# Folding the value and output weights in 64-row matmuls on both halves of the rows

**Trace summary.** The page is one execution under the profiler, slowest core; times in us unless marked ns, Lnnn a source line. Parts: engine busy times, 40 slices in busy tenths (PEclk is TensorE's granted clock), DMA queues, the critical chain, the costliest instruction groups (busy, mean ns, idle before and its releaser), DMA issues.

```text
span 581.9 us, 11762 instructions; the slowest of 8 cores (575.0 to 581.9 us)
## 1 busy us (share of the span) xinstructions
PE 506.4 (87%) x3982; PEld 378.2 (65%) x3982; DVE 441.5 (76%) x968; ACT 401.4 (69%) x771; POOL 254.7 (44%) x232
## 2 busy tenths in 40 slices
PE   4899999667989889889889889889889889889774
PEld 3466665345677677677677677677677677677763
DVE  5555574577688888888889889889889889879612
ACT  1637674235677877877877877877877878877654
POOL 6000000044574474475475475475475465465400
PEclk9999999877899999999999999999999999999976
DMA  6935443000001000101000220003000100000000
GB/s 167 183 98 145 100 149 115 1 0 0 12 1 50 26 1 1 45 4 66 10 1 1 48 74 1 3 25 94 2 1 2 37 1 2 2 2 1 2 1 14
DMA packets 22246, 21.62 MB, mean 37 GB/s; under 512 B 7470, under 2 KB 19372, under 8 KB 21292
## 3 DMA queue, kind: packets, MB, share of 16 engines
q1 hardware_dynamic: 21756, 20.41, 13.6%
q10 hardware_dynamic: 432, 0.46, 0.4%
HBM read 20.67 MB, written 0.20 MB: 36 GB/s over the span
## 4 chain that ended last, share of the span: by engine, by line
DVE 35%; PE 35%; issue 18%; ACT 4%; SPq 3%; DMA 3%; DVEq 1%; POOL 1%; ACTq 0%; POOLq 0%
PE ps L368 5%; PE ps L618 5%; DVE arena L1133 4%; PE ps L459 4%; PE ps L561 4%; DVE small L1157 4%; PE ps L511 4%; DVE small L1122 3%; PE ps L638 3%; PE ps L443 3%; DVE arena L1073 3%; DMA arena<-const_own_mask 3%; DVE small L1150 2%; DVE arena L1083 2%; DVE arena L1196 2%
## 5 line engine op out<-in xcount | busy, mean ns | idle before, releaser
L368 PE MATMUL ps<-ident,arena 128*128 128x128 f32 x588 | 94.4, 292 | 41.0 <-DVE arena L1133 20.3
L368 PEld LDWEIGHTS ps<-ident,arena 128*128 128x128 f32 x588 | 68.7, 146 | 71.2 <-DVE arena L1133 23.9
L1310 POOL TENSOR_TENSOR arena<-arena,small 128x512 f32<-128x512 f32 x40 | 41.8, 1045 | 138.4 <-DVE small L1150 138.4
L511 PE MATMUL ps<-wqk,arena 128*128 128x512 f32 x160 | 86.6, 637 | 5.9 <-issue 4.5
L597 PEld LDWEIGHTS ps<-arena,wvo 128*128 128x128 f32 x640 | 76.1, 195 | 8.7 <-issue 8.6
L597 PE MATMUL ps<-arena,wvo 128*128 128x128 f32 x640 | 76.3, 279 | 0.0
L1303 POOL TENSOR_TENSOR arena<-arena,small 128x512 f32<-128x512 f32 x40 | 50.0, 1271 | 23.8 <-DVE small L1115 23.8
L1282 POOL TENSOR_TENSOR arena<-tabb,scl 128x256 f32<-128x256 f32 x20 | 14.6, 733 | 103.1 <-PE ps L368 103.1
L1296 POOL TENSOR_TENSOR arena<-arena 128x512 f32<-128x512 f32 x40 | 50.8, 1270 | 15.7 <-DVE arena L1083 15.7
L561 PEld LDWEIGHTS ps<-KT,QTz 128*64 128x64 f32 x1280 | 41.9, 140 | 20.7 <-issue 16.8
L819 ACT ACTIVATE QTz<-ps 64x512 f32<-64x512 f32 x80 | 47.3, 591 | 5.6 <-PE ps L368 4.7
(11 more groups left out here) (135 smaller groups left out, 1007.1 us busy)
## 6 DMA issues: line engine op xcount, KB each, us to landing
wqk<-in_L_ffn_Wqkv SPq DMA_DIRECT2D x6, 1024.0 KB, 5.2
arena<-values_by_channel SPq DMA_DIRECT2D x4, 512.0 KB, 6.2
arena<-in_L_ffn_Wo SPq DMA_DIRECT2D x8, 256.0 KB, 7.8
w1b<-in_L_ffn_W SPq DMA_DIRECT2D x6, 341.0 KB, 3.0
arena<-const_own_mask SPq DMA_DIRECT2D x1, 1216.0 KB, 16.6
arena<-in_L_attn_x SPq DMA_DIRECT2D x4, 256.0 KB, 7.6
tabb<-values_by_channel SPq DMA_DIRECT2D x2, 512.0 KB, 8.6
wqk<-in_L_ffn_Wo SPq DMA_DIRECT2D x4, 256.0 KB, 9.9
```

The lines of the kernel that those rows point to most:

```text
L368: return nc.tensor.transpose(o, i, ident[0:n, 0:n])
L511: return mm(o, xs[e % 2][:, W:], wqk[:, w:w + 512], start=True, stop=True)
L1310: G.tensor_tensor(s_, s_, smax[:, 8 * h:8 * h + 8][:, :, None].broadcast_to([P, H // 2, NK]), ALU.subtract).then_inc(S["g_sub%d" % h], 1)
```

**Old kernel.**

| | before |
|---|---|
| median of 3 runs (lowest to highest) | 581.12 us (580.33 to 583.09) |
| profiled execution, span of the slowest core | 581.9 us |
| spans of the 8 cores | 575.0 to 581.9 us |
| TensorE busy / weight loads | 506.4 us (87%) / 378.2 us (65%) |
| VectorE / ScalarE / GpSimd busy | 441.5 / 401.4 / 254.7 us |
| TensorE busy from 50 to 70 us | 20.00 of 20.00 us |
| ScalarE / VectorE busy from 50 to 70 us | 14.25 / 11.22 us |

**Computes.**

```python
qkv = x @ Wqkv                                   # [n, 128] @ [128, 3 * 1024]
q, k, v = jnp.split(qkv, 3, -1)                  # 16 heads of 64 channels
...
out = local_attention(q, k, v)
out = out.transpose(0, 2, 1, 3).reshape(b, n, INNER)
return out @ Wo                                  # [n, 1024] @ [1024, 128]
```

**Change tried.** A unit becomes half a layer, so there are 12 instead of 24. Each head has a matmul of its own with 64 rows and 128 columns: the even head of a pair on rows 0 to 63 into bank 6, the odd one on rows 64 to 127 into bank 7. One ScalarE copy of 128 x 1024 elements reads both banks and writes the heads in their order. `Wo` is loaded by one transfer a layer, not two, into a tile of 1024 columns without the zeros, and the clearing of these tiles by GpSimd goes. Both banks belong to each unit, so a unit waits for the copy of the one just before it, where it waited for the one before that. The own-token buffer `x2n` is moved to the end of the arena.

```diff
-FOLD = [(_l, _i) for _l in range(L) for _i in range(4)]
+FOLD = [(_l, _i) for _l in range(L) for _i in range(2)]
...
-        wo_st = [buf(2048), buf(2048), wqk[:, 2048:4096]]
-        before = off[0]
-        x2n = buf(OWN).rearrange("p (t d) -> p t d", t=OT)
+        wo_st = [buf(1024), buf(1024), wqk[:, 2048:3072]]
+        before = 190 * P - OWN
+        assert off[0] <= before
+        x2n = arena[:, before:].rearrange("p (t d) -> p t d", t=OT)
...
-                pairs = wo_st[st].rearrange("p (a r d) -> p a r d", a=PR, r=2)
-                heads = wo[l].rearrange("(a r p) d -> r p a d", a=PR, r=2)
-                for r in range(2):
-                    sp.dma_start(pairs[DH * r:DH * r + DH, :, r, :], heads[r]).then_inc(s_wst[st], 16)
-
-            sp.wait_ge(g_fold, 1)
+                sp.dma_start(wo_st[st].rearrange("p (a d) -> p a d", a=PR), wo[l].rearrange("(a p) d -> p a d", a=PR))\
+                    .then_inc(s_wst[st], 16)
+
...
-                o = bank(6 + u % 2)
-                if u >= 2:
-                    pe.wait_ge(a_f, u - 1)
-                pe.wait_ge(s_wst[l % STAGE], 48 * (l // STAGE + 1))
-                for p in range(2):
-                    a = 2 * i + p
-                    last = mm(o[:, 256 * p:256 * p + 256], wv_st[l % STAGE][:, P * a:P * a + P],
-                              wo_st[l % STAGE][:, 256 * a:256 * a + 256], start=True, stop=True)
+                if u >= 1:
+                    pe.wait_ge(a_f, u)
+                pe.wait_ge(s_wst[l % STAGE], 32 * (l // STAGE + 1))
+                for p in range(PR // 2):
+                    a = P * (PR // 2 * i + p)
+                    for r in range(2):
+                        rows = slice(DH * r, DH * r + DH)
+                        last = mm(bank(6 + r)[:, P * p:P * p + P], wv_st[l % STAGE][rows, a:a + P],
+                                  wo_st[l % STAGE][rows, a:a + P], start=True, stop=True)
...
-                A(wvo[:, 2048 * l + 512 * i:2048 * l + 512 * i + 512], bank(6 + u % 2), ACT.Copy).then_inc(a_f, 1)
+                o = 2048 * l + 1024 * i
+                A(wvo[:, o:o + 1024].rearrange("p (a r d) -> p r a d", a=PR // 2, r=2),
+                  ps[:, 6 * BANK:8 * BANK].rearrange("p (r a d) -> p r a d", r=2, a=PR // 2), ACT.Copy).then_inc(a_f, 1)
...
-            for st in range(STAGE):
-                last = G.memset(wo_st[st], 0.0)
-            last.then_inc(g_fold, 1)
```

More of the change, by code:

```diff
@@ L243, in program @@
         t_q, t_k, t_v, a_qk, v_v = sem("t_q"), sem("t_k"), sem("t_v"), sem("a_qk"), sem("v_v")
-        g_fold, t_f, a_f = sem("g_fold"), sem("t_f"), sem("a_f")
+        t_f, a_f = sem("t_f"), sem("a_f")
         t_s, v_nm, a_e = sem("t_s"), sem("v_nm"), sem("a_e")
@@ L313, in _ @@
             for l in range(STAGE, L):
-                sp.wait_ge(t_f, FOLD.index((l - STAGE, 3)) + 1)
+                sp.wait_ge(t_f, FOLD.index((l - STAGE, 1)) + 1)
                 fold_weights(l)
```

**Predicted.** TensorE was taken to bound the chunk stage: 9.2 us saved, less some 2 us of wait and about 1 us for ScalarE, the mask up to 1 us earlier, ends it some 6.5 us earlier, giving 574.5 us (569.5 to 580).

**Effect.** Run time went down by 1.0%.

| | before | after |
|---|---|---|
| median (lowest to highest), runs | 581.43 us (580.33 to 583.09), 4 | 576.14 us (575.49 to 576.85), 4 |
| ratio to before, 95% interval | | 0.990 (0.9875 to 0.9924) |
| spans of the 8 cores, median of them | 575.0 to 581.9, 577.9 us | 571.0 to 573.6, 572.3 us |
| first score starts, median of the cores | 31.95 us | 31.37 us |
| chunk stage, from the first score to the first own score | 49.96 us on 5 cores, 50.57, 50.58 and 50.76 on the cores whose mask came late | 45.50 to 45.52 us on all 8 |

The change makes the kernel 5.3 us faster. The chunk stage is the stretch in which TensorE makes the global attention's scores, with the folds between them.

What follows compares the result with a forecast made beforehand.

Steps and rivals of the forecast that it cites:

- TensorE bounds the chunk stage, and the fold's 24 units take 20.6 us of it.: Chunk stage: TensorE alternates 1.72 us of scores and 0.86 us of fold without a gap; 24 x 0.86 = 20.6 us.
- 64-row matmuls on alternating halves of the rows overlap.: Fold matmuls: 64-row ones of 256 columns cost 0.22 us each, where a 128-row one of that width costs 0.43.
- A unit of half a layer takes 0.95 us, 12 of them 11.4 us, so 9.2 of the 20.6 us leave TensorE's path.: Fold in the chunk stage: 0.86 us a unit if weight loads keep up, taken as 0.95; 9.2 us leave TensorE's path.
- the tail of the last record: Block of 8 matmuls with 64 rows and 256 columns: of its 2.00 us about 0.27 is this tail, leaving 1.73.
- Some 2 us turn into a wait at the fourth chunk of scores, because the mask of the first lands late.: Early chunk stage: first chunk waits for its mask until 37.16 us, its exponential ends at 40.04; some 2 us become a wait.
- up to 1 us, for the issues saved: Mask of the first chunk: may land up to 1 us earlier with three issues fewer ahead of it.
- ScalarE nears TensorE, which costs about 1 us in the short last chunks.: Last chunks: ScalarE's total falls little, 12 copies of about 1.05 us for 24 of 0.60; costs about 1 us.
- GpSimd's clearing was off the path.: Clearing of the Wo tiles by GpSimd: claimed to be off the path; no size was given.
- What follows shifts whole.: After the chunk stage: the rest should shift whole, as TensorE bounds the own attention and its weights have long landed.

**Why the prediction was right, and where its steps were not.**

The forecast was 574.5 us, in a range of 569.5 to 580; measured were 576.1 us, from 581.4. Of these 5.3 us, 4.5 came off the chunk stage, the stretch of the global attention's scores with the folds between them: 45.51 us instead of 49.96.

*TensorE bounds the chunk stage, and the fold's 24 units take 20.6 us of it.* Right. The scores take 29.2 us (34 times 512 columns at 0.858 us), with the units 49.8, and the stage took 49.96 us.

*64-row matmuls on alternating halves of the rows overlap.* Right, and this is the main cause of the outcome: 64-row matmuls on the two halves of the rows run in pairs. Two records, one on each half, start within 0.007 us of each other, and a pair takes 0.112 us, as one record of 128 columns does alone. With nothing changed but the order, one half's four matmuls of a unit first and then the other's, the chunk stage took 51.50 us instead of 45.51, and the kernel 583.3 us, no faster than before. The Trainium skill, "TensorEngine Tiling (Array Packing)", Key Properties, says that different tiles can load weights and multiply in parallel; the pairs in the trace agree.

*A unit of half a layer takes 0.95 us, 12 of them 11.4 us, so 9.2 of the 20.6 us leave TensorE's path.* This is the step that was mis-sized: a unit takes 0.89 us inside and 1.29 us in all, and 24 x 0.86 - 12 x 1.29 = 5.2 us leave the path. The 0.40 us are the step from 128-row scores to 64-row folds and back: the weight loads on both sides are exposed, and the engine waits 0.1 us each time before them. With each unit cut in two around a score matmul, so that there were 24 such steps instead of 12 and nothing else was new, the stage grew by 4.90 us (12 x 0.40 = 4.8) and the kernel took 581.9 us. The forecast took its unit from a later block of eight matmuls with 64 rows and 256 columns and put all that exceeded its pairs down to the tail of the last record. The block starts at 209.26 us, and the next matmul of TensorE, with 128 rows, in the same timeline of the kernel before:

```profile
211.19 1.97 PE L368 MATMUL ps<-ident 128*128 128x128 f32 x16
```

That is 1.93 us for 8 pairs of 0.216 us, or 1.73 us. So 0.20 us of a step already stood in the trace before, and the second record behind it came 0.06 us late. The Trainium skill, "TensorEngine Tiling (Array Packing)", Key Properties, states the rule, "Changing tiling mode (not just tile) drains the TensorE"; the trace agrees, with 0.40 us for in and out.

*Some 2 us turn into a wait at the fourth chunk of scores, because the mask of the first lands late.* Wrong: TensorE waited for it on no core. The large mask, which VectorE adds to the first chunk, had landed by 30.7 us on every core, where it came as late as 36.9 us before. One transfer for Wo a layer, to all 128 rows, left packets of 512 B at 30 ns where two transfers, to 64 rows each, had them at 49. With the two transfers put back alone they took 48 ns again and the mask landed 2.4 us later in the median. The forecast had allowed up to 1 us, for the issues saved. Of the 4.5 us by which the mask landed earlier in the median, the two transfers account for 2.4, through slower packets and three more issues together. The other 2.1 us stay open; the clearing is not their cause, since with it alone put back the mask landed at 30.4 us. The Trainium skill, "DMA: Bandwidth & Descriptors", Rules for kernel authors, advises one 128-partition transfer in place of two to disjoint halves, since these share the same engines; the queue's share here, 55% against 84%, is in line with that advice. Why a packet takes longer when only half of the rows are written was not isolated.

*ScalarE nears TensorE, which costs about 1 us in the short last chunks.* Right in size, and half right in its reason. On the slowest core TensorE waited 0.34 us at 61.8 us and 0.42 us at 75.2 us for the copy of the unit before, since both banks belong to each unit. The first wait is in the middle of the stage, where ScalarE had idle time: its queue holds the copy behind an exponential, and that waited for VectorE's maximum.

```profile
59.62 1.09 ACT L751 ACTIVATE ps<-ps,small 128x1024 f32<-128x1024 f32 x1 [0.96 <-DVE small L1018]
...
60.72 1.02 ACT L740 ACTIVATE wvo<-ps 128x1024 f32<-128x1024 f32 x1
```

From 70.5 us to the end of the second wait at 75.2 us ScalarE was idle for only 0.27 us; there its load is the cause, as the forecast had it.

*GpSimd's clearing was off the path.* Wrong. With the clearing put back alone, the first score started on no core before 31.92 us, and before on none before 31.93; in the changed kernel the earliest was 30.75 us. In the median of the cores it came 0.6 us earlier in the changed kernel than before, and only 0.1 to 0.5 us earlier in three more kernels without the clearing, as the landing of the inputs sets the start of many cores. The three memsets that were put back end at 6.0 us, but they push two later ones back, and with these two VectorE operations of 8 columns took 0.74 and 0.53 us instead of 0.17 and ended within 0.03 us of them, though neither engine waits for the other by a semaphore. The Trainium skill, "SBUF — State Buffer", in "SBUF: two separate sides", says that VectorE in some modes and GpSimd take a shared pair of ports exclusively; the common ends in the trace agree.

*What follows shifts whole.* Right: from the end of the chunk stage to the end of the kernel the median of the cores is 495.7 us before and 494.9 after, inside the spread between cores (493.1 to 499.4).

The sum was close in part by luck. The stage was to end 6.5 us earlier, from 9.2 less 2 less 1 with up to 1 us back. It ended 5.4 us earlier in the median, from 5.2 less 0.8 in the stage, 0.6 before it, and a small rest from three cores that no longer wait for the mask. A saving too large by 4 us and a wait of 2 us that never came partly cancelled.

That the clearing delays the start and that two transfers delay the mask is shown in the traces; in the time of the whole kernel neither is told apart from the spread of the runs.

**What to carry to other kernels.**

Half-height matmuls on alternating halves of the rows doubled TensorE's rate, but each step between full-height and half-height work has a price, 0.40 us for in and out here, so such work belongs in few long blocks: with 24 blocks instead of 12 the same work gave nothing back. Order the queue so that neighbours lie on different rows: with four of one half and then four of the other a unit took 1.84 us instead of 1.29. A clearing on GpSimd may sit on no chain of waits and still stretch what is on one, and splitting a transfer by rows may slow the packets of a whole queue; look at the duration of the small operations and packets beside them.

**What the runs showed of the hardware that was not expected.**

- The stage of TensorE's work repeats to 0.02 us on all cores and in four kernels (45.51, 51.50 and 50.41 us), while its start varies by up to 2.6 us between the cores of one run (30.97 to 33.53 us with the two transfers put back; there the first part of the inputs landed at 4.1 us on the earliest core and at 7.5 us on the latest).
- Where four matmuls of one half of the rows were followed by four of the other, the first of the second half did not wait for the end of the first half: in each unit of 16 records six started in pairs, and the unit took 1.84 us, not the 2.1 us of a strict sequence with its two switches.
- Weights for a 128-row matmul are loaded under a running 128-row matmul (0.43 us ahead), and weights for a 64-row one under a running 64-row one; across the change of height the load waited. A change of width does the same: in the kernel before, behind matmuls with weights of 128 rows and 64 columns, the load for the next matmul with weights of 128 columns starts with that matmul, at 201.85 us, and its second record follows 0.53 us behind the first instead of 0.43.
